# A quantizer pass two tiles back in the tail, other double steps for the value products, another order on VectorE

**Trace summary.** The page is one execution under the profiler, slowest core; times in us unless marked ns, Lnnn a source line. Parts: engine busy times, 40 slices in busy tenths (PEclk is TensorE's granted clock), DMA queues, the critical chain, the costliest instruction groups (busy, mean ns, idle before and its releaser), DMA issues.

```text
span 1497.4 us, 32151 instructions
## 1 busy us (share of the span) xinstructions
PE 1341.1 (90%) x10401; PEld 869.8 (58%) x10401; DVE 1099.4 (73%) x2972; ACT 1022.3 (68%) x2147; POOL 942.2 (63%) x1695
## 2 busy tenths in 40 slices
PE   6589999999999999999999999999999999999655
PEld 4355565656666565656665666666665666666433
DVE  3266666777887778777887788777887788777665
ACT  3268778877778777876777677877777777776111
POOL 3056667766776667766776667766776677778210
PEclk7679999999999999999999999999999999999765
DMA  2210011101110111101110111101110111000000
GB/s 73 67 37 25 12 48 46 36 5 57 47 34 23 43 41 39 34 5 57 47 34 23 45 40 42 31 6 56 46 34 9 47 43 37 17 9 9 14 11 9
DMA packets 58653, 50.06 MB, mean 33 GB/s; under 512 B 15621, under 2 KB 43078, under 8 KB 58488
## 3 DMA queue, kind: packets, MB, share of 16 engines
q1 hardware_dynamic: 58488, 48.03, 11.4%
HBM read 10.04 MB, written 4.19 MB: 10 GB/s over the span
## 4 chain that ended last, share of the span: by engine, by line
PE 48%; DVE 32%; issue 10%; ACT 7%; POOL 2%; SPq 1%; DVEq 0%; ACTq 0%; DMA 0%; POOLq 0%
PE values_ps L1297 11%; DVE pair_max L866 9%; PE scores_ps L1269 9%; PE rowmax_ps L1252 7%; ACT above L625 4%; DVE wide_q L348 3%; DVE quant L323 3%; DVE quant L339 3%; PE miscA L1326 2%; DVE wide L940 2%; PE miscB L1329 2%; DVE quant L329 2%; DVE gated L934 2%; PE miscB L1316 2%; PE miscB L1309 1%
## 5 line engine op out<-in xcount | busy, mean ns | idle before, releaser
L567 POOL TENSOR_TENSOR prob_lo<-prob 128x256 f16<-128x256 f32 x1024 | 632.3, 638 | 441.4 <-ACT above L625 438.3
L675 ACT ACTIVATE prob<-scores_ps 128x512 f32<-128x512 f32 x1024 | 612.3, 601 | 213.0 <-PE scores_ps L1269 208.9
L866 DVE CUSTOM_DVE_ANT_0 pair_max<-rowmax_ps,above 128x512 f32<-128x512 f32 x512 | 351.9, 687 | 242.6 <-ACT above L625 231.9
L1269 PE MATMUL scores_ps<-cq,kk 100*128 100x512 f32 x1024 | 402.6, 466 | 13.1 <-ACT prob L675 12.3
L625 ACT ACTIVATE above<-rowmax_ps 128x512 f32<-128x512 f32 x512 | 304.5, 595 | 24.0 <-PE rowmax_ps L1252 21.8
L569 POOL TENSOR_TENSOR prob_lo<-prob 128x128 f16<-128x128 f32 x512 | 241.6, 472 | 4.5 <-ACT prob L675 4.5
L1269 PEld LDWEIGHTS scores_ps<-cq,kk 100*128 100x128 f32 x1024 | 172.9, 192 | 122.2 <-issue 54.1
L1297 PE MATMUL values_ps<-prob,c_full 128*64 128x384 f32 x1024 | 223.2, 515 | 16.2 <-DVE context L903 16.2
L1252 PE MATMUL rowmax_ps<-kk,cq 98*128 98x512 f32 x512 | 215.6, 421 | 21.6 <-DVE row_max L866 21.5
L1252 PE MATMUL rowmax_ps<-kk_diff,cq 98*128 98x512 f32 x512 | 208.3, 407 | 8.5 <-DMA kk_diff<-stage_hi 8.2
L1283 PE MATMUL values_ps<-cval,prob 128*128 128x65 f16 x2560 | 183.6, 194 | 7.7 <-POOL prob_lo L569 7.2
(11 more groups left out here) (207 smaller groups left out, 1798.0 us busy)
## 6 DMA issues: line engine op xcount, KB each, us to landing
kk<-stage_hi SPq DMA_DIRECT2D x128, 66.0 KB
kk<-stage_hi SPq DMA_DIRECT2D x128, 64.0 KB
kk<-stage_lo SPq DMA_DIRECT2D x128, 64.0 KB
kk_diff<-stage_hi SPq DMA_DIRECT2D x64, 66.0 KB
x_in<-in_L_attn_h_t_dram SPq DMA_DIRECT2D x8, 512.0 KB, 4.3
x_res<-in_L_attn_h_t_dram SPq DMA_DIRECT2D x64, 64.0 KB, 1.9
out_dram<-y SPq DMA_DIRECT2D x64, 64.0 KB
cq<-cq SPq DMA_DIRECT2D x8, 392.0 KB
```

Of the source, the lines that this page charges most:

```text
L567: pool.tensor_tensor(prob_lo[:, r, part], prob[:, r, part], prob_hi[:, r, part], ALU.subtract)
L675: nc.scalar.activation(prob[:, u % 2 * NRING + tile % NRING, :], scores_ps[u % 2][:, :], ACT.Exp).then_inc(prob_ready, 1)
L866: nc.vector.tensor_tensor_reduce(out=pair_max[:, :], in0=rowmax_ps[1][:, :], in1=above[:, j % 2, :], scale=1.0, scalar=LOWEST, op0=ALU.add ...
L1269: mm(to[:, :], kk[h][:, t * P:(t + 1) * P], cq[par][h % 2][:, cols(half)], start=True, stop=True)\
```

**Old kernel.**

| | before |
|---|---|
| time, median of 3 | 1498.83 us (1497.79 to 1498.96) |
| time of the profiled execution | 1499.34 us |
| its span | 1497.4 us |
| PE (TensorE) busy | 1341.1 us, 90% |
| DVE (VectorE) busy | 1099.4 us, 73% |
| ACT (ScalarE) busy | 1022.3 us, 68% |
| POOL (GpSimd) busy | 942.2 us, 63% |
| chain that ended last | PE 48%, DVE 32%, issue 10%, ACT 7% |

**Reference program.**

```python
x = x + attention(layernorm(x))      # softmax(q k^T * scale) v, W_O, biases
x = x + ffn(layernorm(x))

def fp4_quant_dequant(x):            # blocks of 16 along the last dim
    scale = max(max(abs(xb)) / 6.0, 1e-12)
    q = GRID[searchsorted(MID, abs(xb / scale))] * sign(xb) * scale

gate, y = fp4_linear(x, w_gate), fp4_linear(x, w_up)     # 128 -> 352
out = fp4_linear(silu(gate) * y, w_down)                 # 352 -> 128
```

**Modification.** The value products go to other double steps, with the tiles after the head's end now from tile 5 on for the f16 groups. On VectorE's steady order the copy of the context, the variance, the gate, the normalizations and the quantizer's multiplication by the inverse scale (`divide`) stand earlier, and `up` stands behind `normalize_whole`. In the tail the joint quantizer pass takes the normalized rows of tile i and the gated rows of tile i - 2 instead of i - 1, gate and up of tile i - 1 follow the pass, TensorE makes them ahead of the next tile's projection, and there is one pass more. x2 has a buffer for each of the eight tiles instead of four.

```diff
--- before.py
+++ after.py
@@ -96,16 +96,17 @@
     NRING = 6
     NSPLIT = 5
     SPLIT = NSPLIT * P - HALF
-    F_TILES = {4: (0, 3), 7: (3, 6)}
-    P_TILES = {5: (0, 2), 6: (2, 4)}
-    P_TILES_NEXT = {1: (4, 6), 2: (6, 8)}
+    F_TILES = {4: (0, 2), 6: (2, 5)}
+    P_TILES = {5: (0, 2), 7: (2, 4)}
+    P_TILES_NEXT = {0: (4, 6), 2: (6, 8)}
+    F_NEXT = 5
     WIDE = D + I
     FW = 2 * DC
     QK = 3 * DC + 2
     IK = [(k, min(P, I - k)) for k in range(0, I, P)]
     NIK = len(IK)
     NB_H = I // FP4_BLOCK
-    NX2 = 4
+    NX2 = NT
     PLEAD = NSTEP + 8
     W = DC + 1
     GROUPS = [(g, min(3, H - g)) for g in range(0, H, 3)]
@@ -763,15 +764,15 @@
                     copy_shift(0)
             all_batches(batch)
             copy_context_t((B - 1) * NT, TAIL[0])
-            for k in range(NT + 2):
+            for k in range(NT + 3):
                 i = (B - 1) * NT + k
                 if k < NT + 1:
                     copy_xq_t(i - 1, TAIL[2])
+                    tanh(i - 1, TAIL[3])
                 if k + 1 < NT:
                     copy_context_t(i + 1, TAIL[0])
-                if k < NT + 1:
-                    tanh(i - 1, TAIL[3])
-                copy_hq_t(i - 2, TAIL[5])
+                if k != 1:
+                    copy_hq_t(i - 2 if k == 0 else i - 3, TAIL[5])
 
 
         @block.vector
@@ -940,13 +941,13 @@
                 nc.vector.scalar_tensor_tensor(out=hidden, in0=gated[:, :], scalar=0.5, in1=up_ps[:, 0:I],
                                                op0=ALU.mult, op1=ALU.mult).then_inc(hidden_ready, 1)
 
-            def largest(i, q):
+            def largest(i, q, lag=1):
 
                 chain_q.begin(dve, i)
                 if q is not quantize_hidden:
                     dve.wait_ge(x2n_ready, i + 1)
                 if q is not quantize_x:
-                    dve.wait_ge(hidden_ready, i)
+                    dve.wait_ge(hidden_ready, i - lag + 1)
                 q.largest()
 
             def store_quantized(i, q):
@@ -1025,39 +1026,41 @@
                             cq_low(b + 1, nxt, 0, miscA)
                     if weights:
                         wquant.scales()
+                    if before:
+                        move_context(n - 1)
                     if s1:
                         chain_v.wait()
                         if last and h >= H - 1:
                             nc.vector.memset(pair_max[:, 0:NT], 0.0)
                     reduce_probe(3)
-                    if before:
-                        move_context(n - 1)
                     if s1:
                         aggregate2()
+                        variance2(i)
                     if not (last and h + 1 >= H):
                         split_maxima(n + 1, h + 1)
-                    if s1:
-                        variance2(i)
+                    if s2:
+                        gate(i - 1, STEADY[3])
                     if h == 0 and not last:
                         row_statistics(b + 1, 1)
                     if weights:
                         wquant.invert()
                     reduce_probe(4)
-                    if s2:
-                        gate(i - 1, STEADY[3])
-                        up(i - 1, STEADY[4])
                     if before:
                         normalize_whole(*before)
+                    if s2:
+                        up(i - 1, STEADY[4])
+                    if s1:
+                        normalize_x2(h, i)
                     if h == 0 and not last:
                         statistics(b + 1)
                     if weights:
                         wquant.divide()
                     reduce_probe(5)
                     if s1:
-                        normalize_x2(h, i)
                         largest(i, q)
                         q.scales()
                         q.invert()
+                        q.divide()
                     if weights:
                         wquant.exponents()
                     reduce_probe(6)
@@ -1071,7 +1074,6 @@
                         if h == 5:
                             split_values(b + 1, nxt, miscB)
                     if s1:
-                        q.divide()
                         q.exponents()
                         q.steps()
                     if weights:
@@ -1157,15 +1159,13 @@
             nc.vector.memset(pair_max[:, 0:NT], 0.0)
             aggregate2()
             variance2((B - 1) * NT)
-            for k in range(NT + 1):
+            for k in range(NT + 2):
                 i = (B - 1) * NT + k
                 s1, following = k < NT, k + 1 < NT
-                q = quantize_both if s1 else quantize_hidden
+                q = quantize_x if k == 0 else quantize_both if s1 else quantize_hidden
                 if s1:
                     normalize_x2(k, i)
-                gate(i - 1, TAIL[3])
-                up(i - 1, TAIL[4])
-                largest(i, q)
+                largest(i, q, 2)
                 if following:
                     front(k + 1)
                 q.scales()
@@ -1178,10 +1178,15 @@
                 q.divide()
                 q.exponents()
                 q.steps()
-                add_out((i - 2) // NT, (i - 2) % NT, i - 2, TAIL[6])
+                if k != 1:
+                    out_tile = i - 2 if k == 0 else i - 3
+                    add_out(out_tile // NT, out_tile % NT, out_tile, TAIL[6])
                 q.add()
                 q.subtract()
                 store_quantized(i, q)
+                if k < NT + 1:
+                    gate(i - 1, TAIL[3])
+                    up(i - 1, TAIL[4])
             add_out(B - 1, NT - 1, B * NT - 1, TAIL[6])
 
 
@@ -1328,8 +1333,8 @@
             def up_product(i, up_dst):
                 mm(up_dst[:, 0:I], xq_t[:, :], wgu_t[:, 1, :], start=True, stop=True).then_inc(gate_up, 1)
 
-            def turn_hq(i, dst):
-                pe.wait_ge(quantized, i + 2)
+            def turn_hq(i, dst, lag=1):
+                pe.wait_ge(quantized, i + lag + 1)
                 for t, (k, m) in enumerate(IK):
                     last = tr(dst[0:m, t * P:(t + 1) * P], hq[:, k:k + m], ident[:, :])
                 last.then_inc(hq_transposed, 1)
@@ -1384,9 +1389,9 @@
                                     pe.wait_ge(c_ready, b + 2)
                             if slots[0]:
                                 project_kk(*slots[0], slots[0][0] % 2)
+                        if d == 1:
                             if behind:
-                                split_values(*behind, NT - 2, NT, before)
-                        if d == 1:
+                                split_values(*behind, F_NEXT, NT, before)
                             if in_stage(b, h, 4):
                                 pe.wait_ge(y_ready, i - 2)
                             if s2:
@@ -1529,31 +1534,32 @@
             kk_read(0, 3)
             pe.wait_ge(c_ready, 1)
             all_batches(batch)
-            split_values(B - 1, H - 1, NT - 2, NT, 1)
-            for d in P_TILES_NEXT:
-                whole_values(B - 1, H - 1, *P_TILES_NEXT[d], 1)
+            whole_values(B - 1, H - 1, *P_TILES_NEXT[0], 1)
+            split_values(B - 1, H - 1, F_NEXT, NT, 1)
+            whole_values(B - 1, H - 1, *P_TILES_NEXT[2], 1)
             turn_values(B * H - 1)
             pe.wait_ge(values_used[0], B * H + 1)
             pe.wait_ge(y_ready, (B - 1) * NT - 2)
             turn_context(B - 1, 0, 1, TAIL[0])
             for k in range(2):
                 attention_out((B - 1) * NT, TAIL[1], k)
-            for k in range(NT + 2):
+            for k in range(NT + 3):
                 i = (B - 1) * NT + k
                 if k < NT + 1:
                     turn_xq(i - 1, TAIL[2])
+                    pe.wait_ge(hidden_ready, i - 1)
+                    gate_product(i - 1, TAIL[3])
+                    up_product(i - 1, TAIL[4])
                 if k + 1 < NT:
                     turn_context(B - 1, k + 1, 1, TAIL[0])
                     pe.wait_ge(x2_ready, i + 1)
                     for part in range(2):
                         attention_out(i + 1, TAIL[1], part)
-                if k < NT + 1:
-                    pe.wait_ge(hidden_ready, i - 1)
-                    gate_product(i - 1, TAIL[3])
-                    up_product(i - 1, TAIL[4])
-                turn_hq(i - 2, TAIL[5])
-                pe.wait_ge(y_ready, i - 2)
-                down_out(i - 2, TAIL[6])
+                if k != 1:
+                    tile, lag = (i - 2, 1) if k == 0 else (i - 3, 2)
+                    turn_hq(tile, TAIL[5], lag)
+                    pe.wait_ge(y_ready, tile)
+                    down_out(tile, TAIL[6])
 
 
 # ---- launch: one core; inputs and outputs as the reference has them ----
```

**Predicted.** TensorE, nearly always busy at full clock, was taken to bound the steady part, leaving only its waits to win. About 0.45 us a head over 56 heads gives 25 us, the tail about nothing: 1474 us, range 1457 to 1495.

**Effect.** Faster: a run takes 4.0% less time than it did.

The changed kernel takes 1439.58 us (four runs, 1433.31 to 1441.73) against 1498.89 us: a ratio of 0.9599, with a 95% interval of 0.9567 to 0.9631. The profiled execution, 1433.31 us, is the fastest of the four, 6 us under their median.

A forecast was written before the change was run, and what follows sets the result against it.

The forecast's parts named there:

- Some turn into new waits: Steady heads: other engines follow closely, so of at most 0.80 us a head about 0.45 us remains as gain.
- The wait for the row maxima: Steady heads: given no gain; only waits for stored rows (0.54 us) and normalized context (0.26 us) were counted.
- The bracketed idle time: Steady heads: TensorE's two waits, 0.54 and 0.26 us, taken as at most 0.80 us a head to win.
- The heads without a feed-forward stage: Outside the sum: the gain was counted only over 56 heads with this stage, 25 us.
- Covering the wait in front of the xq transpose: Steady heads: three tiles of f16 products ahead of the xq transpose cover the 0.54 us wait for stored rows.
- VectorE's idle stretches: Steady heads: VectorE idles 1.13 us ahead of one reduction of the maxima; the context copy moves there.
- the multiplication of 1.08 us: Steady heads: quantizer multiplication between two later reductions makes VectorE late; moved one reduction earlier, where less is waiting.
- The strongest way to a slower kernel: Later f16 groups delay normalization and maxima 0.2 us a head, tail loses 3 us: 1513 us; slower by over 0.2%: 0.11.
- about nothing: Tail: 10.3 us a tile against 11.15; six cycles save 5 us, the additional pass and drain return 4 to 5.

**Why the forecast missed: right direction, less than half of the gain.**

**The main cause.** The kernel is 59 us faster (1439.6 against 1498.9) because TensorE waits far less for VectorE in the steady heads. Over the same 54 heads of the steady part (granted clock 1.00 in both) the traces show 55.1 us of such waits in the kernel before and 11.2 in the changed one, and that stretch is 50.7 us shorter. Two parts bring that about, and neither alone is the cause. With only VectorE's order changed the kernel took 1460.2 us (38 less), with only the double steps of the value products changed 1465.2 us (33 less), with both and the old tail 1440.6 us (58 less). VectorE's share of the chain that ended last fell from 32% to 7%.

**"Some turn into new waits" is the step that failed, and the largest miss.** The prediction counted two waits of TensorE for VectorE, 0.80 us a head, and let 0.45 of them remain as gain, because the other engines would make TensorE wait in their place. Measured were 0.94 us a head over 54 heads. In the changed kernel both waits are gone from these heads, and no large new one came: ScalarE's probabilities hold up TensorE by 4.2 us in all, as before, and GpSimd's low halves by nothing, where it was 3.4. ScalarE's busy time in a plain head is 14.35 us of now 18.30; TensorE's own is 18.16. New waits did show where one part was changed alone: 0.7 us for GpSimd from head 3 to head 4 with VectorE's order alone, 0.34 us for the row maxima in a plain head with only the products behind the head's end moved. The 0.35 us a head that the prediction took off make 20 us over its 56 heads.

**The wait for the row maxima was left out: wrong.** The plain head that the prediction read has two bracketed waits. Most heads also prepare the next batch, and over the 54 heads TensorE waited for three things that VectorE makes: 20.4 us for the stored rows, 16.2 for the normalized context and 18.5 for the row maxima. Of the third, 7.3 us went. The heads gain unequally. The intervals that start in heads 3, 4 and 5, where VectorE has the split of keys, queries or values to do beside the quantizer, gained 2.26, 2.02 and 1.75 us in one traced batch, no other more than 1.0, and the one that starts in head 0 lost 1.0. Over six batches with another one behind them the mean is 0.93 us a head, less than the 1.06 us of a plain head; so the plain head misled in the shape more than in the sum.

**The bracketed idle time was taken for the whole cost of a wait: wrong.** The plain head fell by 1.06 us, from 19.36 to 18.30, more than the 0.80 us of the two brackets. The matmuls' busy time fell too, from 18.57 us in a traced head to 18.16, at a granted clock of 1.00 in both. Records of matmuls overlap, so a part of the delay stood in busy time. The trace of before showed it already. The last probe products ahead of the two waits:

```profile
1320.30 0.50 PE L1252 MATMUL rowmax_ps<-kk,cq 98*128 98x512 f32 x1
1330.34 0.40 PE L1252 MATMUL rowmax_ps<-kk,cq 98*128 98x512 f32 x1
```

The transpose that waited for the stored rows started at 1321.34, 1.04 us after its probe; elsewhere in that trace the shortest such step is 0.23 us, so 0.81 us were lost, where the bracket said 0.54. The values product that waited for the context started at 1331.00, 0.66 us after its probe; the shortest such step is 0.32 us, so 0.34 us were lost, where the bracket said 0.26. Together that estimate is 1.15 us, near the 1.06 that went.

**The heads without a feed-forward stage were given nothing: wrong by about 7 us.** The sum ran over 56 of 64 heads. In the traces the first batch took 7.0 us less, behind the set-up.

**Covering the wait in front of the xq transpose: right that it goes, wrong as the worth of the double steps.** With only the products behind the head's end moved the kernel took 1491.3 us, 7 less than before, and a plain head did not gain at all (19.47 us). The other 26 us of the double steps came only with the groups inside the head: three f16 tiles in double step 6, behind the next batch's projection, where VectorE is late, instead of in 7. The prediction gave those groups no term.

**VectorE's idle stretches: right; the multiplication of 1.08 us as a reason in every head: wrong.** The copy of the context went into the idle stretch ahead of one reduction (1.13 us idle before, 0.70 after), the wait for the normalized context went, and VectorE's order alone took a plain head to 18.78 us. With only the quantizer's multiplication moved, by one reduction of the maxima, the kernel took 1483.5 us, 15 less. In the plain head the multiplication took 1.08 us before and 0.66 after that move, yet the head stayed at 19.37 us (19.36 before). The intervals that start in heads 3, 4 and 5 gained 0.5, 1.2 and 0.9 us, and there the multiplication had taken 0.63 to 0.66 us all along. There the gain came from its place, not from its length.

**One cost was not foreseen.** The interval from head 0 to head 1 is 1.0 us slower, 22.01 against 21.00 us. VectorE's order is the cause: 21.87 with it alone, 21.40 with the multiplication alone, and 20.46 with the double steps alone. In that head VectorE also has the next batch's statistics; that the work moved ahead is delayed by them was not tested. The quantizer's multiplication takes 0.97 us there instead of 0.73. Among the largest waits of the changed kernel in this interval are:

```profile
PEld rowmax_ps L1257 <- DVE row_max L867: 2.5, 2, 1.5
DVE pair_max L867 <- ACT above L626: 1.7, 2, 1.3
PE rowmax_ps L1257 <- DVE row_max L867: 1.7, 2, 1.1
```

The strongest way to a slower kernel, that the f16 groups hold up the normalization of the split context by 0.2 us in every head, did not show: with the double steps alone all eight intervals of a traced batch stayed level or fell.

**The tail: the tile's time was right at one clock, and "about nothing" was near.** The estimate was 5.4 us from the store to the residual and 4.87 from there to the next store's end, 10.3 us a tile; the trace has 5.51 and 4.69 us, 10.2. It named neither the wait of gate's product for VectorE's product with up of the tile before (0.73 us idle) nor the clock. The attention projection took 0.68 us in these tiles; at the lower clock it takes 1.19, and the new tile takes 11.25 us and gains nothing over the old 11.15. With the new tail alone the kernel took 1495.8 us against 1498.4, 2.6 us less; with both steady parts in place it is worth 1.0 us by the medians and 4.7 by the two traced executions (121.7 and 126.5 us behind the last mark), of which the one with the new tail ran at the higher clock.

The granted clock in the tail's windows reads 0.50 over some ten us and 0.84 over others, between 1.2 GHz (0.50) and 2.4 GHz (1.00), and the engine has pauses of 2.3 to 2.9 us a tile there. The Trainium skill's page "TensorE: Matmul & The Clock Gate", section "What's actually happening", says that the gate knows only half and full clock and that the point of the change varies from run to run. The trace agrees so far as it goes: the same matmuls take either 1.19 or 0.68 us in tiles of one design. The changed kernel's four runs differ by 8.4 us, and the one at 1433.3 us has the highest mean clock (0.961, the others 0.952 to 0.954). That the tail's clock makes the whole of that difference was not measured, as only one of the four was traced.

**Left open.** The groups inside the head were measured only as the difference between two kernels, 1491.3 and 1465.2 us. Which of them counts, the f16 tiles in double step 6 or the f32 pair in 7, was not separated.

**What to carry to other kernels.**

When one engine is busy nine tenths and another holds a third of the last chain, the gain to be had is better read from the steps between the first engine's instructions, waiting against unbroken, than from the sum of its bracketed waits (here 1.15 and 0.80 us a head, and 1.06 went). Add the waits up over the whole steady part, not over a plain iteration; here that showed a third wait, of 18.5 us. A late helper engine can be met from two sides, by moving its work into its idle stretches or by putting independent work of the main engine where it is late, and where both meet the same wait their gains overlap (38 and 33 us alone, 58 together).

**What the runs showed that was not expected.**

- One multiplication of 480 columns on VectorE took 1.08 us in one place of a head and 0.66 in another, and over all calls its median fell from 0.730 to 0.659 us with the change. The traces show when. In the kernel before, 36 of its 63 calls in the joint pass start while GpSimd's split of the low halves is running, and each of them ends 0.51 or 0.52 us after that split ends, whatever the wait before; the other 27 take 0.63 to 0.66 us. With only the multiplication moved one reduction earlier, 56 of 63 start beside no such split and take 0.66 us. So its length follows from where it falls against GpSimd's work.
- In the tail the same design runs a tile in 10.21 or 11.25 us, as the granted clock is 0.84 or 0.50, while the old tail hardly follows the clock: in the kernel with both steady parts and the old tail a tile took 11.16 us at 0.50 (1356.90 to 1368.06) and 11.13 at 0.65 (1379.22 to 1390.35).
- Putting work of TensorE where it waited did not help the plain head when it was the only move (19.47 against 19.36 us), while the same move with the groups inside the head shifted too gave 19.03.
